# First batch and weights of two stages made in the stage ahead, and smaller signals inside them

## The chip, the core and the metric

The kernel runs on one core of a Trainium2 chip. The metric is the device time of one execution in microseconds. Engines: PE (TensorE, matrix products and transposes), DVE (VectorE), ACT (ScalarE), POOL (GpSimd), SP (SyncE, issues most DMAs). Each runs its own list of instructions in order and waits for the others on semaphores. PSUM is the memory that products are written to, SBUF the memory that everything else works in.

## The reference

Eight sequences of 512 tokens with 256 features go through two layers, each of an attention and a feed-forward part. Every part begins with a layer norm, scaled and shifted by rows made from a conditioning vector, and ends with a gated residual.

```python
x = x + ga * attention(h)          # layer 0: 16 heads of 128, causal, softmax
x = x + gb * experts(h)            # router softmax, best 4 of 128, eight basis products
                                   # mixed by token, shared expert beside them
x = x + ga * gla_block(h)          # layer 1: rmsnorm, linear attention in chunks of 64
                                   # with decay, 8 heads, then rmsnorm and silu FFN
x = x + gb * sparse_ffn(h)         # best 2 of every 4 hidden values kept
```

In the experts `base = silu(x @ w_gate) * (x @ w_up)` has eight blocks of 128 columns, mixed by a matrix `mix` made of the amplitudes; the router decides with what weight. In the linear attention each step of a chunk needs exp of cumulated decays, a state carried from chunk to chunk, a norm of each head, and the gate.

## The kernel before

`build` calls five stages one after the other: `modulation_stage`, `attention_stage`, `moe_stage` (the experts), `gla_stage` (the linear attention with its FFN), `sparse_ffn_stage`. Each is a block of its own: `Alloc.end` closes it, clears its semaphores, and no engine starts the next before all have ended. Between stages the activations go through DRAM (x1, x2, x3), one batch (a sequence, four tiles of 128 tokens) at a time.

All matrix products are in float32 with both operands split into a high and a low half (`fp32r`), as three products (`products`, lines 64 to 66). Weights are therefore split too, each once: a high half by a copy, and a low half by a subtraction (`low`, line 71). In attention POOL does it during batch 0 (`split`). In `moe_stage` and `gla_stage` a `SplitWeights` object loads all weights at the stage's start, ACT makes the high halves, DVE the low ones, POOL the largest of the low ones.

*Attention* loops over 8 batches of 8 pairs of heads. The projections of queries and keys come from `w_qk`, an arena of SBUF from which SP copies each head into `staged` some heads ahead. The place of a pair is "first", "second", "middle", "next" or "last". "next" is the last pair of a batch that has a following batch: PE transposes the normed input of that (line 433), ACT modulates (570), DVE halves (656, 71). Its moments (214 to 219) are made behind pair 1, its norm (224 to 240) ahead of pair 7. Batch 7 ends with "last" and has none of it. For each head DVE adds the mask and finds the top (685), ACT takes exp (595), DVE scales (693, with the reciprocal of 689 once a head), PE transposes (486), multiplies by the values and projects out (508).

*Experts*: for a batch, PE makes router products (`route`), shared products (`shared_up`), then for each of four tiles gate and up (`gate_up`, two halves), into PSUM `gu`. ACT takes silu, DVE multiplies (`base`, line 1272), weighs (1281), POOL adds the eight blocks in a tree (1006, 1008, 1012), PE transposes the result (`turn_mixed`, 1069), and later `down` uses it. `route_tops` to `route_weights` (1187 to 1214) find the best four experts; PE transposes their weights (1046). A batch is normed, modulated and halved (`NormedInput`) while the batch before it is worked on, but batch 0 is so before the loop.

*Linear attention*: two `Lane` objects hold even and odd batches. A step works on one batch (`now`), the FFN of the one before (`back`) and the front of the one to come (`coming`). Each engine's order in a step is written out by hand at the end of its block. The front of a batch: moments and layer norm, scale and shift, squares (ACT 1783), root, `root_norm` (DVE 1944) to `hn`, PE transposes (`inputs`, 1587), ACT `high_half` (1789), DVE `low_half` (1955), low rank, queries and keys, decay logits, values and gates (ACT copies 1822), keys by token (PE 1631). `states` (DVE 2013) carries the state, `outputs` (PE 1674, 1680) uses it, then come the head norm, `project_out`, `add_out` (2048), `second_norm` and the FFN.

## Time and profile before

| | us |
|---|---|
| median of 3 runs | 2724.63 (2723.43 to 2725.63) |
| the profiled execution, time | 2721.51 |
| its span | 2719.9 |
| experts, DVE's first instruction | at 1458.55 |
| linear attention, POOL's first instruction | at 1825.92 |

The page gives each engine's busy time as a share of the span. In the timeline a row is a start, a duration, engine, line, operation, output and inputs, and in brackets how long the engine stood idle before it and what ended that. A wait of one engine matters only if others wait for it in turn. PE at its lower clock takes about twice as long for the same product; the rows of windows show the granted clock as a share of full speed.

### The profile page before, as it was taken

What the parts mean: (1) busy time and instruction counts of PE and PEld (TensorE: products, weight loads), DVE (VectorE), ACT (ScalarE), POOL (GpSimd) and SP (SyncE); (2) the same over time, 40 slices, a digit from 0 to 9 for tenths busy, and PEclk for the clock granted to TensorE, in tenths of its full rate; (3) what the DMA queues carried; (4) which work ended last, traced back from release to release, by engine and by line L of the source; (5) the groups of instructions that cost most, each with busy time, mean ns of one, the idle gap of its engine ahead of it and who ended that gap; (6) DMA issues with size and microseconds to landing.
All of it is one profiled execution on the core that took longest, in us unless ns stands there. A gap on an engine that the chain in (4) does not pass through costs nothing. (4 is left out here: it accounts for less than half of the span.)

```text
span 2719.9 us, 46185 instructions
## 1 busy us (share of the span) xinstructions
PE 2455.8 (90%) x15736; PEld 2135.3 (79%) x15736; DVE 1932.5 (71%) x4694; ACT 1291.8 (47%) x2873; POOL 330.5 (12%) x301
## 2 busy tenths in 40 slices
PE   5999999999999999999995999965999999759997
PEld 3898989989989899898994787853776677548886
DVE  4777767677777777767776777745777766359997
ACT  2555555555555555555553333314555444245552
POOL 4700000000000000000001332322222231110000
PEclk7999999999999999999997999986999999869999
DMA  4412112111121121111112101121010000021111
GB/s 137 145 47 72 47 47 79 46 50 68 46 80 46 47 74 52 72 46 47 70 41 80 34 26 50 42 64 43 29 43 33 30 30 19 18 95 34 51 36 43
DMA packets 82861, 146.68 MB, mean 54 GB/s; under 512 B 6288, under 2 KB 60064, under 8 KB 82096
## 3 DMA queue, kind: packets, MB, share of 16 engines
q1 hardware_dynamic: 80176, 136.76, 14.1%
q0 software_dynamic: 2560, 8.39, 1.0%
q8 instruction: 61, 1.00, 0.2%
q14 instruction: 64, 0.52, 0.1%
HBM read 61.15 MB, written 16.88 MB: 29 GB/s over the span
## 5 line engine op out<-in xcount | busy, mean ns | idle before, releaser
L595 ACT ACTIVATE att_probs<-att_probs,att_neg_top 128x128 f32<-128x128 f32 (+3 forms) x512 | 283.7, 555 | 300.7 <-DVE att_neg_top L685 297.5
L685 DVE CUSTOM_DVE_ANT_0 att_probs<-att_work,keep_causal 128x128 f32<-128x128 f32 (+3 forms) x512 | 229.4, 488 | 111.6 <-PE att_work L66 82.5
L64 PE MATMUL att_proj<-att_hTh,att_staged 128*128 128x512 f32 x512 | 200.7, 392 | 8.5 <-DVE att_hTl L71 7.3
L71 DVE TENSOR_TENSOR att_probs_tl<-att_work,att_probs_th 128x384 fp32r<-128x384 f32 (+1 forms) x384 | 206.1, 592 | 0.8 <-ACT att_probs_th L607 0.8
L66 PE MATMUL att_proj<-att_hTh,att_staged 128*128 128x512 f32 x512 | 201.2, 393 | 0.0
L65 PE MATMUL att_proj<-att_hTl,att_staged 128*128 128x512 f32 x512 | 200.9, 392 | 0.0
L575 ACT ACTIVATE att_qkTh<-att_proj 128x512 fp32r<-128x512 f32 x256 | 148.4, 587 | 86.0 <-PE att_proj L66 86.0
L486 PE MATMUL att_work<-keep_ident,att_probs 128*128 128x128 f32 x1280 | 164.7, 276 | 22.5 <-DVE att_probs L693 22.5
L607 ACT ACTIVATE att_probs_th<-att_work 128x384 fp32r<-128x384 f32 (+1 forms) x384 | 174.1, 533 | 15.6 <-PE att_work L486 15.5
L64 PE MATMUL att_work<-att_qkTh 128*128 128x128 f32 (+3 forms) x512 | 166.1, 324 | 14.0 <-DVE att_qkTl L71 11.8
L71 DVE TENSOR_TENSOR att_qkTl<-att_proj,att_qkTh 128x512 fp32r<-128x512 f32 x256 | 164.9, 682 | 18.2 <-ACT att_qkTh L575 18.2
L693 DVE TENSOR_SCALAR att_probs<-att_probs,att_inv_total 128x128 f32<-128x128 f32 (+3 forms) x512 | 170.4, 397 | 4.5
L793 POOL TENSOR_TENSOR moe_weightsl<-moe_raw,moe_weightsh 128x2048 fp32r<-128x2048 f32 x2 | 9.6, 4824 | 1336.7 <-ACT moe_weightsh L777 1336.7
L65 PE MATMUL att_work<-att_qkTl,att_qkTh 128*128 128x128 f32 (+3 forms) x512 | 166.5, 325 | 0.0
L66 PE MATMUL att_work<-att_qkTh,att_qkTl 128*128 128x128 f32 (+3 forms) x512 | 165.5, 323 | 0.0
L66 PE MATMUL att_z_ps<-att_probs_th,att_vl 128*128 128x512 f32 (+3 forms) x512 | 165.4, 323 | 0.0
L65 PE MATMUL att_z_ps<-att_probs_tl,att_vh 128*128 128x512 f32 (+3 forms) x512 | 164.5, 321 | 0.0
L486 PEld LDWEIGHTS att_work<-keep_ident,att_probs 128*128 128x128 f32 x1280 | 137.6, 140 | 26.8 <-DVE att_probs L693 26.5
L64 PE MATMUL att_z_ps<-att_probs_th,att_vh 128*128 128x512 f32 (+3 forms) x512 | 158.3, 309 | 0.0
L508 PE MATMUL att_o_ps<-att_w_oh,att_zTh 128*128 (+1 forms) x512 | 149.8, 292 | 1.4 <-DVE att_zTl L71 1.4
L64 PE MATMUL att_proj<-att_w_vh,att_hTh 128*128 (+1 forms) x512 | 149.7, 292 | 0.0
L71 DVE TENSOR_TENSOR att_zTl<-att_z_ps,att_zTh 128x512 fp32r<-128x512 f32 x128 | 88.3, 690 | 81.4 <-ACT att_zTh L584 80.6
(350 smaller groups left out, 7255.3 us busy)
## 6 DMA issues: line engine op xcount, KB each, us to landing
att_staged<-att_w_qk SPq DMA_DIRECT2D x128, 512.0 KB, 2.9
att_x_in<-in_x_dram SPq DMA_DIRECT2D x8, 512.0 KB, 5.3
att_raw<-in_wqk_dram POOLq DMA_DIRECT2D x16, 256.0 KB, 3.4
att_x_res<-in_x_dram SPq DMA_DIRECT2D x8, 512.0 KB, 4.7
x<-att_raw SPq DMA_DIRECT2D x8, 512.0 KB, 3.2
moe_x<-x SPq DMA_DIRECT2D x8, 512.0 KB, 5.0
moe_residual<-x SPq DMA_DIRECT2D x8, 512.0 KB, 4.6
x<-moe_y SPq DMA_DIRECT2D x8, 512.0 KB, 3.3
```

Source lines behind the costliest of these rows:

```text
L64: nc.tensor.matmul(out, still[0], moving[0], start=start, stop=False, **kw)
L65: nc.tensor.matmul(out, still[0], moving[1], start=False, stop=False, **kw)
L66: return nc.tensor.matmul(out, still[1], moving[0], start=False, stop=stop, **kw)
L71: return nc.vector.tensor_tensor(out, whole, high.bitcast(F32), ALU.subtract)
L486: mm = nc.tensor.transpose(work[:, bank, c:c + P], probs[:, off[i] + j * P:off[i] + (j + 1) * P], ident[:])
L508: mm = nc.tensor.matmul(o_ps[:, t, :], zT[a][i][:, at], w_o[j][:, bass.ds(h, 1), :].rearrange("p o n -> p (o n)"), start=(first and t % 2 ...
L575: nc.scalar.activation(qkT[0][:, w], proj[:, w], ACT.Copy).then_inc(qk_high.sem, 1)
L595: nc.scalar.activation(row, row, ACT.Exp, bias=neg_top[:, i:i + 1], scale=-1.0, accum_out=total[:, i:i + 1]).then_inc(exp_done.sem, 1)
L607: nc.scalar.activation(probs_t[0][:, lo:hi], work[:, bank, 0:hi - lo], ACT.Copy).then_inc(pt_high.sem, 1)
L685: nc.vector.tensor_tensor_reduce(out=probs[:, off[i]:off[i + 1]], in0=work[:, bank, col:col + n], in1=keep["causal"][:, S - n:S], scale=-s ...
L693: ins = nc.vector.tensor_scalar(row, row, inv_total[:, i:i + 1], None, ALU.mult)
L793: self.nc.gpsimd.tensor_tensor(self.halves[1][:, at], self.raw[:, at], self.halves[0][:, at].bitcast(F32), ALU.subtract).then_inc(self.rea ...
```

## The change

Four things.

1. The experts' weights are one array `moe_w`. At the end of attention's block, POOL fetches it in 12 pieces of 512 columns into `raw` and splits each into the arena that held `w_qk`; a piece waits until the pair that lay there has been staged for the last time. The arena and `first_hT` live on into the next stage (`MoeFront`). Attention's batch 7 gets the place "next": its "following batch" is batch 0 of x1, modulated with the experts' rows. The experts begin with `route(0, 0)`.
2. In the last batch of the experts, SP loads batch 0 of x2, its rows and the first four weights of the linear attention (`GlaFront.load`), DVE norms (t = 1), scales and shifts (t = 2), takes root and norm (end) and makes the low halves of the weights, ACT the high halves and the squares. The linear attention begins with PE's transposes of `hn`.
3. The other weights of the linear attention (`g_o` to `g_down`) are split later, by ACT and DVE only: ACT behind the first `spread_queries`, DVE behind `states` of step 0.
4. Smaller signals: `turn_mixed` of tile 2 goes behind the first half of `shared_up`; `kd` is made first and has its own signal `kd_made`; `hn_done` and `h2_done` count four tiles, `x1_done` two halves; ACT's third copy of values goes behind the squares.

```diff
@@ attention_stage
-            pair(b, PAIRS - 1, "next" if more else "last")
+            pair(b, PAIRS - 1, "next")
...
+                wait_apart(sp, ht_in_psum.sem, ht_in_psum.done(b))
+                if last:
+                    sp.wait_ge(y_stored.sem, y_stored.done(0))
+                following = tokens(io["x1"], 0) if last else tokens(io["x"], b + 1)
+                sp.dma_start(x_in[:], following).then_inc(x_loaded.sem, 16)
...
+            for i, (high, rest) in enumerate(front.pieces):
+                n = 2 + i % 2
+                for a in range(2):
+                    pool.wait_ge(stage_loaded[a].sem, stage_loaded[a].after((B - 1) * PAIRS + front.pair_under(i), 16))
+                pool.wait_ge(raw_loaded[n].sem, raw_loaded[n].after(PAIRS + i // 2, 16))
+                nc.gpsimd.tensor_copy(high, raw[:, n]).then_inc(front.high, 1)
+                pool.wait_ge(front.high, i + 1)
+                nc.gpsimd.tensor_tensor(rest, raw[:, n], high.bitcast(F32), ALU.subtract).then_inc(front.split, 1)
+                if i + 2 < len(front.pieces):
+                    pool.wait_ge(front.split, i + 1)
+                    fetch_expert(i + 2)
@@ class MoeFront
+    def pair_under(self, i):
+        return i * 2 * self.piece // (2 * 4 * KD * P)
@@ moe_stage, PE
-                    if t:
+                    if t and not (t == TILES - 1 and not last):
                         turn_mixed(b, t - 1)
...
-                    shared_up(b + 1, 1 - q, lambda i: base_done.after(b * TILES + TILES - 1, i + 1))
-
-            xin.transpose(pe, 0)
-            pe.wait_ge(w.ready, w.count("router"))
+                    shared_up(b + 1, 1 - q, lambda i: base_done.after(b * TILES + TILES - 1, i + 1),
+                              lambda: turn_mixed(b, TILES - 2))
+
             route(0, 0)
-            pe.wait_ge(w.ready, w.count("sh_up"))
@@ moe_stage, ACT and DVE
+                    if t == 1 and last:
+                        following.w.split_high(act, "gk_w1", "g_vg")
...
+                    if t == 1 and last:
+                        following.normalise(dve)
...
+                        if t == 2 and c == 0 and last:
+                            following.modulate(dve)
...
+                if last:
+                    following.first_norm(dve)
@@ gla_stage, DVE
+                nc.vector.tensor_tensor(ln.kd, ln.Y[:, 1, :], ln.g, ALU.mult).then_inc(ln.kd_made.sem, 1)
                 nc.vector.scalar_tensor_tensor(ln.qe, ln.Y[:, 0, :], hk ** -0.5, ln.eb, ALU.mult, ALU.mult)
                 nc.vector.tensor_tensor(ln.ke, ln.Y[:, 1, :], ln.enb, ALU.mult)
-                nc.vector.tensor_tensor(ln.kd, ln.Y[:, 1, :], ln.g, ALU.mult)
...
+                for h in range(2):
+                    t = slice(2 * h, 2 * h + 2)
+                    nc.vector.tensor_tensor(ln.h0[:, t, :], ln.Yt[:, t, :], ln.pre[:, t, :], ALU.add).then_inc(ln.x1_done.sem, 1)
...
                     states(*now, 1, chunks - 1)
+                    if not back:
+                        w.split_low(dve, "g_o", "g_down")
```

How it moves instructions, at three places. POOL at the end of attention, behind the split of its own last weights (`att_w_ol`); `moef_arena` is the shared arena, `in_moe_w_dram` the experts' weights. After the change:

```order
L443 CAST att_w_oh<-att_raw 128x512
L447 TENSOR_TENSOR att_w_ol<-att_raw,att_w_oh 128x512
L460 DMA att_raw<-in_moe_w_dram 128x512 x2
L470 CAST moef_arena<-att_raw 128x512
L472 TENSOR_TENSOR moef_arena<-att_raw,moef_arena 128x512
L460 DMA att_raw<-in_moe_w_dram 128x512
```

Before, this engine's list ended with the first two rows; now twelve rounds of cast, subtraction and fetch follow.

DVE in step 0 of the linear attention, from the masked scores to the norm of the coming batch (`gla_area` and `glaf_area` hold states and scores, `rms` is the root). Before:

```order
L1993 TENSOR_TENSOR gla_area<-gla_X,gla_tri 128x1024
L2013 SCALAR_TENSOR_TENSOR gla_area<-gla_area,gla_ebl 128x256 x6
L1949 TENSOR_SCALAR gla_rms_v<-gla_sq 128x4
L232 TENSOR_SCALAR gla_rms_root<-gla_rms_v 128x4
L224 TENSOR_TENSOR gla_rms_tmp<-gla_rms_root 128x4
```

And after:

```order
L2117 TENSOR_TENSOR glaf_area<-gla_X,gla_tri 128x1024
L2137 SCALAR_TENSOR_TENSOR glaf_area<-glaf_area,gla_ebl 128x256 x6
L71 TENSOR_TENSOR gla_weightsl<-gla_area,gla_weightsh 128x512
L71 TENSOR_TENSOR gla_weightsl<-gla_area,gla_weightsh 128x1536 x3
L2073 TENSOR_SCALAR glaf_rms_v<-gla_sq 128x4
L232 TENSOR_SCALAR glaf_rms_root<-glaf_rms_v 128x4
```

Four subtractions stand between the states and the root of the coming batch; three of them were POOL's.

PE at the end of an expert batch, from the last gate and up products to the shared products. Before:

```order
L65 MATMUL moe_gu<-moe_weightsl,moe_hTh 128x512
L66 MATMUL moe_gu<-moe_weightsh,moe_hTl 128x512
L1069 MATMUL moe_mixed_ps<-keep_ident,moe_mixed 128x128
L64 MATMUL moe_gu<-moe_hTh,moe_weightsh 128x512
L65 MATMUL moe_gu<-moe_hTl,moe_weightsh 128x512
```

And after, from the end of the first shared half:

```order
L65 MATMUL moe_gu<-moef_first_hTl,moef_arena 128x512
L66 MATMUL moe_gu<-moef_first_hTh,moef_arena 128x512
L1125 MATMUL moe_mixed_ps<-keep_ident,moe_mixed 128x128
L64 MATMUL moe_gu<-moef_first_hTh,moef_arena 128x512
L65 MATMUL moe_gu<-moef_first_hTl,moef_arena 128x512
```

The transpose of the mixed tile stands 12 products later, between the two shared halves.

## Rows read from the trace of the kernel before

**Rows 1.** The page's busy time of PE: us, share of the span, instructions.

```profile
PE 2455.8 (90%) x15736; PEld 2135.3 (79%) x15736; DVE 1932.5 (71%) x4694; ACT 1291.8 (47%) x2873; POOL 330.5 (12%) x301
```

**Rows 2.** Timeline of PE, first transposes of the routes: start, duration, idle in brackets.

```profile
1494.24 0.63 PE L1046 MATMUL moe_route_ps<-keep_ident,moe_rest 128*128 128x128 f32 x4 [1.53 <-DVE moe_rest L1214]
```

**Rows 3.** Windows of PE: stretch, length, busy (count), granted clock, DMA share, GB/s.

```profile
1475.00:1481.00 6.00, 5.38 (x24) 0.50 0.02 6
1728.00:1731.00 3.00, 3.00 (x7) 0.50 0.00 0
```

**Rows 4.** Timeline of DVE at the experts' start, then the scale's DMA (KB, landing).

```profile
1458.55 0.51 DVE L1294 MEMSET moe_probs<- 128x544 f32 x1 [4.62 <-PEq L96]
...
1485.91 0.68 DVE L1187 TENSOR_REDUCE moe_top_logit<-moe_route_ps 128x4 f32<-128x512 f32 x1
...
moe_e_scale<-in_expert_scale_dram SPq DMA_DIRECT2D x1, 0.5 KB, 3.2
```

**Rows 5.** Timeline of DVE, reciprocals of heads 2 and 15, batches 6 and 7.

```profile
1128.92 0.18 DVE L689 RECIPROCAL att_inv_total<-att_total 128x4 f32<-128x4 f32 x1 [0.88 <-ACT att_probs L595]
...
1268.74 0.18 DVE L689 RECIPROCAL att_inv_total<-att_total 128x4 f32<-128x4 f32 x1 [0.88 <-ACT att_probs L595]
...
1302.79 0.18 DVE L689 RECIPROCAL att_inv_total<-att_total 128x4 f32<-128x4 f32 x1 [0.88 <-ACT att_probs L595]
...
1440.72 0.18 DVE L689 RECIPROCAL att_inv_total<-att_total 128x4 f32<-128x4 f32 x1 [0.88 <-ACT att_probs L595]
```

**Rows 6.** Timeline behind head 15, DVE of batches 6 and 7, PE of 7.

```profile
1273.18 1.61 DVE L71 TENSOR_TENSOR att_probs_tl<-att_work,att_probs_th 128x512 fp32r<-128x512 f32 x3
...
1443.59 1.62 DVE L71 TENSOR_TENSOR att_probs_tl<-att_work,att_probs_th 128x512 fp32r<-128x512 f32 x3 [0.78 <-ACT att_probs_th L607]
...
1446.29 0.40 PE L64 MATMUL att_z_ps<-att_probs_th,att_vh 128*128 128x512 f32 x1
```

**Rows 7.** Windows of DVE's line 693, batches 0 and 7, and POOL's timeline in batch 0.

```profile
56.00:146.00 90.00, 18.11 (x35) 0.98 0.39 129
1282.00:1372.00 90.00, 11.48 (x36) 1.00 0.17 66
...
46.10 0.62 POOL L412 CAST att_w_qk<-att_raw 128x512 f32 x1
...
49.77 0.62 POOL L412 CAST att_w_qk<-att_raw 128x512 f32 x1
```

**Rows 8.** Timeline of PE and DVE at the end of an expert batch.

```profile
1727.25 0.33 PE L1069 MATMUL moe_mixed_ps<-keep_ident,moe_mixed 128*128 128x128 f32 x1 [1.50 <-POOL moe_mixed L1012]
1727.86 0.79 PE L64 MATMUL moe_gu<-moe_hTh,moe_weightsh 128*128 128x512 f32 x1 [0.29 <-DVE moe_base L1272]
...
1727.12 1.28 DVE L1272 TENSOR_TENSOR moe_base<-moe_silu,moe_gu 128x512 f32<-128x512 f32 x2 [0.22 <-DVE moe_best_sum L1209]
```

**Rows 9.** Timeline of DVE at the end of the last expert batch.

```profile
1810.16 0.69 DVE L71 TENSOR_TENSOR moe_mixedTl<-moe_mixed_ps,moe_mixedTh 128x512 fp32r<-128x512 f32 x1 [3.94 <-ACT moe_mixedTh L1154]
```

**Rows 10.** Timeline of POOL and PE at the linear attention's start.

```profile
1825.92 0.10 POOL L1518 MEMSET gla_own_head<- 128x4 f32 x1 [16.96 <-POOLq L96]
...
1844.48 1.94 PE L1587 MATMUL gla_X<-keep_ident,gla_area 128*128 128x128 f32 x8 [26.50 <-DVE gla_area L1944]
```

**Rows 11.** Timeline of DVE and PE in step 0 of the linear attention.

```profile
1839.84 1.22 DVE L71 TENSOR_TENSOR gla_weightsl<-gla_area,gla_weightsh 128x1024 fp32r<-128x1024 f32 x1
...
1889.24 1.12 PE L1674 MATMUL gla_Y<-gla_area 128*64 128x256 f32 x4 [8.51 <-DVE gla_area L2013]
...
1891.27 1.14 DVE L1944 TENSOR_SCALAR gla_area<-gla_pre,gla_rms_root 128x256 f32<-128x256 f32 x4
...
1895.04 1.33 PE L1587 MATMUL gla_X<-keep_ident,gla_area 128*128 128x128 f32 x5
```

**Rows 12.** Timeline of ACT in a later step, then PE's waits (total, times, longest).

```profile
1983.07 0.69 ACT L1789 ACTIVATE gla_hTh<-gla_X,gla_norm_cols 128x512 fp32r<-128x512 f32 x1 [0.52 <-PE gla_X L1587]
...
PE gla_X L1587 <- DVE gla_t L1944: 7.9, 6, 6.4
```

More of the change, by code:

```diff
@@ L598, in pair @@
                         v_halves(r)
-                    if not (place in ("next", "last") and a == 1):
+                    if not (place == "next" and a == 1):
                         qk_halves(g + 1)
@@ L696, in pair @@
                         v_halves(r)
-                    if not (place in ("next", "last") and a == 1):
+                    if not (place == "next" and a == 1):
                         qk_halves(g + 1)
@@ L725, in batch @@
                 pair(b, 1, "second")
[L726 to L727 removed]
+                moments(b + 1)
                 with dve.Fori(2, PAIRS - 1) as p:
                     pair(b, p, "middle")
[L730 to L732 removed]
+                normalise(b + 1)
+                pair(b, PAIRS - 1, "next")
                 if more:
@@ L837, in __init__, with pass_first @@
         self.whole_hT = self.xn[:].rearrange("p t d -> p (t d)").rearrange("p (k s) -> p k s", k=KD)
+    def pass_first(self, sp):
+        for s in (self.x_loaded, self.link_n, self.normed, self.in_psum, self.whole, self.ready):
+            sp.sem_inc(s.sem, s.per)
     def tokens(self, b):
@@ L983, in body @@
             def body(b, q, first, last):
-                if not last:
+                if last:
+                    sp.wait_ge(y_stored.sem, y_stored.after(0, 16))
+                    following.load(sp)
+                else:
                     xin.load(sp, b + 1)
```

308 lines of the change are left out of this document (183 added, 125 removed).

## The prediction

> **What bounds the kernel now.** I read the page's busy line first, then PE's longest waits, then the timeline of every engine where the stages meet. TensorE works 90% of the span [rows 1], and in the middle of a stage it hardly waits, so a change pays only where PE stands still: at the two seams. At the seam into the experts it began the first batch's route transposes only at 1494.24 [rows 2], although DVE's first instruction of the stage was at 1458.55 [rows 4]. At the seam into the linear attention POOL's first instruction is at 1825.92 and PE's first transposes are at 1844.48, after 26.50 us of idle [rows 10]. The change moves what fills these two gaps (load, norm, modulation, splitting of weights) into the stage ahead.
>
> **Seam into the experts.** The products of the router no longer wait. PE starts near 1458.7. Its 24 route products took 5.4 us at a granted clock of 0.50, the 1.2 GHz level [rows 3], and PE has been idle since the end of attention, so I take the same: 1464.1. DVE has to make the mixing matrix first: the expert scale lands 3.2 us after its issue [rows 4], with the issue near 1459.5 that is 1462.7, and six small dependent instructions of about 0.2 us (a reciprocal takes 0.18 [rows 5]) end near 1464.0. Neither waits for the other. From the top logits to PE's transposes of the routes it was 1494.24 - 1485.91 = 8.33 us [rows 2, 4], a chain of DVE and ACT that the change leaves alone. New time of the transposes: 1464.15 + 8.3 = 1472.5, **21.7 us earlier**. The 24 shared products end before that, PE pauses again for some 3 us and may run the next tile at the low level; I charge 0.8 (bounds 0 and 1.6). Term: -20.9.
>
> **Price in the last attention batch.** It now takes the path with a next batch: moments, norm, 8 transposes, modulation, halving. Batches 6 and 7 differ in just that. From the reciprocal of head 2 to that of head 15 batch 6 takes 1268.74 - 1128.92 = 139.82 us and batch 7 1440.72 - 1302.79 = 137.93 [rows 5]: +1.9. After head 15, DVE's last low halves of the probabilities end 1273.18 + 1.61 - 1268.74 = 6.05 us behind the reciprocal with a next batch, and 4.49 without; PE takes them 5.57 behind it (1446.29) [rows 6]. So PE waits +0.5. PE's 8 transposes fit into the pause ahead of the probabilities.
> POOL now splits 12 pieces of expert weights here. In batch 0, where POOL split all the time, DVE's 35 scalings of the probabilities averaged 18.11/35 = 0.517 us, and without POOL 11.48/36 = 0.319 [rows 7]: 0.2 us times 36 is 7.1 us in 90 us. A piece took POOL 49.77 - 46.10 = 3.7 us, so 90 us held 24 pieces; 12 pieces cost DVE 3.6 us. DVE has idle time beside PE, so I take +1.0 on the path, bounds 0 and 3.6.
> The Trainium skill, "SBUF — State Buffer", section "SBUF: two separate sides", speaks against this part: VectorE and GpSimd share a port pair as an exclusive lock, and the loser is blocked for the whole instruction. The rows agree in direction, but 0.2 us for each DVE instruction is well under a POOL instruction; blocked for 12 whole pieces the DVE would lose 12 times some 1.9 us, and the sum would be up to 23 us worse.
>
> **Middle of the expert stage.** PE waits 1.50 us for POOL's mixed tile at the end of each batch but the last [rows 8]. The transpose moves behind the first half of the shared products. But those need DVE's product of tile 3, whose first of two instructions starts at 1727.12, and PE begins them at 1727.86, 0.29 us after the transpose [rows 8]. With the transpose gone the same signal still ends the wait. I take 0 for seven batches; below, 7 x 1.5 = 10.5 us gained if the wait went away whole. Behind three of the seven pauses the granted clock was at its low level (one of them in [rows 3]) for some 3.5 us, which a product at half the rate turns into a loss of about 1.6; in all seven it would cost four times that.
> In the last batch DVE gets the norm of the next stage's first batch (5.5 us ahead of tile 1), but its own next-batch work is gone there, and PE has the down products of batch 6 between. At the end DVE stood idle 3.94 us ahead of the last mixed halves [rows 9]; the root and norm of 3.3 us fit in, next to POOL's last tree: +0.5.
>
> **Seam into the linear attention.** PE's transposes come 0.2 us after POOL's start, at 1826.1 instead of 1844.48: **-18.4** [rows 10]. The masks and the three small loads that ACT needs 5.6 us later are issued first now; late by up to 1.6.
> What comes back: the split of the output, gate, up and down weights moves behind the states of step 0, on DVE. 1024 columns take 1.22 us [rows 11], so 1536 take 1.83: three of these and 0.6 for 512 make 6.1 us. Behind them stands the root and norm of the coming batch; it used to begin at 1889.1, with the scaling at 1891.27 [rows 11], 2.2 later, and a first tile of 0.3. PE wants it at 1895.04; it gets it at 1889.1 + 6.1 + 2.5 = 1897.7: +2.6. PE's wait of 8.51 us for the states [rows 11] stays. ACT's 4.7 us of splitting lie in time in which PE and DVE work on scores and states.
>
> **Finer signals in the steps.** Squares start half a sum earlier and go ahead of the third copy of values; the norm frees its tiles one by one. ACT waited 0.52 us for the transposes of the normed rows in a step [rows 12], and its 2.5 us of spread queries bound the rest. I take 0.5 for seven steps, bounds 0 and 0.8: -3.5. The last step has no cover: PE waits 6.4 us for the norm there [rows 12]; half a sum (0.5) and three tiles of the norm (0.8) go: -1.3. Keys by token wait for the values' copy, not for the keys, so the earlier signal of the keys is worth 0.
>
> **Sum.** +1.9 + 0.5 + 1.0 - 20.9 + 0 + 0.5 - 18.4 + 2.6 - 3.5 - 1.3 = -37.6. The profiled execution took 2721.5 us (span 2719.9): 2683.9. It lies 3.1 under the median of the runs; on the median, 2724.6 - 37.6 = **2687 us**. Bounds of the unknown terms alone give 2680 to 2694.
>
> **Rivals.**
> A, less: port and clock give back. POOL costs 3.6, the port's delays reach the expert stage, and the low clock follows all seven pauses (6.4), another 1.6 at the start: 2.6 + 6.4 + 0.8 = 9.8 less gain, 2697. For it: the pause is now 2.4 us in one piece. Against: it fell in only three of seven, and PE absorbed most DVE delay in batch 0.
> B, more: the moved transpose takes the whole 1.5 us per batch: -48, 2676. For it: the wait is named POOL. Against: the 0.29 us behind it [rows 8].
> C, slower: POOL's pieces run late. They overwrite the arena of the query and key weights and may begin only when a pair of the last batch is staged. If they could begin only as attention ends, 12 pieces of 3.7 us would put 44 us ahead of the first expert product: -37.6 + 44 = +6, 2731. It decides once the last piece ends after attention, near 1454. Against: the last two pieces wait for pair 5 of 8, staged a pair ahead, some 80 us before that end.
> The port rule in full is D: 23 us instead of 1, 2709.
>
> **Numbers.** Forecast 0.72, A 0.13, B 0.09, C 0.03, D 0.03. The range 2676 to 2698 takes in A and B and leaves C and D out. About 0.2% (5.4 us) is what a measurement tells from no change: faster 0.96, within it 0.01, slower 0.03.
>
> **What would show it.** Profile after: route products within 0.5 us of the stage's start and route transposes 13 to 14.5 us behind DVE's first instruction; head 2 to head 15 of the last batch near 139.8 to 141; PE's pause before the shared products 2.4 us, ended by DVE, not gone; PE's transposes within 0.5 us of POOL's start in the linear attention; a PE wait of some 2.6 us before the coming rows of step 0, ended by DVE behind a 6 us split. The forecast is wrong if PE waits at either seam for a load or a small signal, or if the batches in the middle of the expert stage change by over 0.5 us each.

## The result and the profile after

The changed kernel takes 2685.5 us (median of 4 runs, 2682.9 to 2688.5) against 2725.1 for the kernel before on the same chip, a ratio of 0.9854 (95% interval 0.9837 to 0.9871), so 1.5% faster. The forecast was 2687. The profiled execution took 2683.0 us where that of before took 2721.5: 38.5 us less, against 37.6 in the sum.

The head of the profile page of the changed kernel (busy time, share of the span, instructions, to be held against [rows 1]; then the granted clock in 40 slices, and the same line of the kernel before):

```profile
span 2681.0 us, 46235 instructions
PE 2448.0 (91%) x15736; PEld 2131.1 (79%) x15736; DVE 1928.6 (72%) x4702; ACT 1283.4 (48%) x2866; POOL 340.8 (13%) x332
PEclk7999999999999999999999999987999999879999
...
PEclk7999999999999999999997999986999999869999
```

TensorE has the same products to do; what went is time in which it stood still. First the seam into the experts, from the timelines of DVE and PE (start, duration, instruction, in brackets the idle time before it and what ended it). They answer to [rows 2 to 4]:

```profile
1462.47 0.51 DVE L1353 MEMSET moe_probs<- 128x544 f32 x1 [4.59 <-PEq L96]
1462.96 0.48 PE L64 MATMUL moe_route_ps<-moef_arena,moef_first_hTh 128*128 128x128 f32 x1 [7.60 <-SPq L893]
1468.38 0.69 DVE L1240 TENSOR_REDUCE moe_top_logit<-moe_route_ps 128x4 f32<-128x512 f32 x1 [1.66 <-PE moe_route_ps L66]
1476.74 0.91 PE L1100 MATMUL moe_route_ps<-keep_ident,moe_rest 128*128 128x128 f32 x4 [1.97 <-DVE moe_rest L1267]
...
1508.04 0.51 PE L64 MATMUL moe_gu<-moe_hTh,moef_arena 128*128 128x512 f32 x1 [2.30 <-DVE moe_base L1327]
1548.32 0.56 PE L64 MATMUL moe_gu<-moef_first_hTh,moef_arena 128*128 128x512 f32 x1 [2.14 <-DVE moe_base L1327]
1589.92 0.80 PE L64 MATMUL moe_gu<-moe_hTh,moef_arena 128*128 128x512 f32 x1 [2.36 <-DVE moe_base L1327]
```

The router's products begin 0.49 us behind the stage's first instruction and the routes' transposes 14.27 us behind it, where it was 35.69. From the top logits to the transposes it is 8.36 us, the chain that the change left alone (8.33). The three rows below the gap are PE's pauses ahead of the shared products: the wait for POOL of [rows 8] is gone from the list and one wait for DVE of 2.1 to 2.4 us stands in its place. The first two lie 40.28 us apart, the second and third 41.60: the clock, more below.

The seam into the linear attention and its first step, PE, POOL and DVE in order of time, against [rows 10, 11]:

```profile
1810.41 0.10 POOL L1649 MEMSET gla_own_head<- 128x4 f32 x1 [16.48 <-POOLq L96]
1810.45 1.94 PE L1716 MATMUL gla_X<-keep_ident,glaf_area 128*128 128x128 f32 x8 [7.29 <-PEq L96]
1854.51 5.69 DVE L71 TENSOR_TENSOR gla_weightsl<-gla_area,gla_weightsh 128x512 fp32r<-128x512 f32 x4
1854.65 1.12 PE L1800 MATMUL gla_Y<-glaf_area 128*64 128x256 f32 x4 [8.82 <-DVE glaf_area L2137]
1862.29 1.14 DVE L2069 TENSOR_SCALAR gla_area<-gla_pre,glaf_rms_root 128x256 f32<-128x256 f32 x4
1862.70 2.12 PE L1716 MATMUL gla_X<-keep_ident,gla_area 128*128 128x128 f32 x8 [2.17 <-DVE gla_area L2069]
```

PE's transposes come with the stage's first instruction instead of 18.56 us behind it. The split of the later weights takes DVE 5.7 us behind the states, and a wait of 2.17 us ahead of the second batch's rows is its price.

The sum, place by place, each between two instructions that both traces have. Of the seven half microseconds that the forecast gave the steps, the table counts one in step 0 and six behind it. "Key transposes" are PE's transposes of the keys of the batch to come, one group in each of the steps 0 to 6.

| from .. to | forecast | measured |
|---|---|---|
| start .. head 0 of the last attention batch | 0 | +1.2 |
| .. first instruction of the experts | +3.4 | +2.7 |
| .. first pause of the experts | -20.9 | -20.2 |
| .. seventh pause | 0 | -0.4 |
| .. end of the expert stage | +0.5 | +1.2 |
| .. first transposes of the linear attention | -18.4 | -18.5 |
| .. key transposes in step 0 | +2.1 | +1.3 |
| .. seven steps | -3.0 | -4.7 |
| .. last step | -1.3 | +0.3 |
| .. end | 0 | -1.8 |

### The profile page after: what moved, and what is told of

Read it like the earlier page. It is cut to its first block and busy times, and to the rows that moved or that the text cites. A ratio compares the mean times of both kernels' runs of the same rounds, so it can differ in the third digit from the quotient of the medians.

```text
span 2681.0 us, 46235 instructions
## 1 busy us (share of the span) xinstructions
PE 2448.0 (91%) x15736; PEld 2131.1 (79%) x15736; DVE 1928.6 (72%) x4702; ACT 1283.4 (48%) x2866; POOL 340.8 (13%) x332
## 5 line engine op out<-in xcount | busy, mean ns | idle before, releaser
L64 PE MATMUL att_proj<-moef_first_hTh,att_staged 128*128 128x512 f32 x512 | 201.4, 393 | 8.9 <-DVE moef_first_hTl L71 6.6
L66 PE MATMUL att_proj<-moef_first_hTh,att_staged 128*128 128x512 f32 x512 | 202.3, 395 | 0.0
L65 PE MATMUL att_proj<-moef_first_hTl,att_staged 128*128 128x512 f32 x512 | 201.9, 394 | 0.0
L470 POOL CAST moef_arena<-att_raw 128x512 fp32r<-128x512 f32 x12 | 7.5, 622 | 1205.0 <-DMA att_staged<-moef_arena 1205.0
L64 PE MATMUL att_proj<-att_w_vh,moef_first_hTh 128*128 (+1 forms) x512 | 149.7, 292 | 0.0
L66 PE MATMUL att_proj<-att_w_vh,moef_first_hTl 128*128 (+1 forms) x512 | 144.7, 283 | 0.0
```

The costliest lines, as they stand in the source:

```text
L64: nc.tensor.matmul(out, still[0], moving[0], start=start, stop=False, **kw)
L65: nc.tensor.matmul(out, still[0], moving[1], start=False, stop=False, **kw)
L66: return nc.tensor.matmul(out, still[1], moving[0], start=False, stop=stop, **kw)
```

## Experiments

Each kernel is the changed one with one edit, unless it says otherwise; each time stands beside runs of the kernel before on the same chip. All intervals of the ratios are about 0.0014 to either side, some 4 us, so differences of 1 or 2 us are read from traces and not from medians.

**The experts' seam alone.** The linear attention is that of the kernel before, and the last expert batch makes nothing ahead.

```diff
-        moe_stage(nc, io, keep, moe_front, gla_front)
-        gla_stage(nc, io, keep, gla_front)
+        moe_stage(nc, io, keep, moe_front)
+        gla_stage(nc, io, keep)    # as before
```

> The changed attention and expert stages with the linear attention of the kernel before, its own weight loads, first norm and coarser signals; the moved transpose stays. Theory (the two seams are independent): the gain up to the linear attention is what the changed kernel's trace shows between the last attention product and that stage's first instruction, 367.4 - 347.9 = 19.4 us, less 2.7 us of price in the last attention batch, so 16 to 17 us under the kernel before, about 2708 us; the linear attention begins about 16.5 us earlier than before and then takes as long as before. Rival (the seams are coupled: the norm and weights of the linear attention, made in the last expert batch, cost time there): then the last expert batch, 41.3 us between its first shared product and its last mixed transpose in the changed kernel, falls to 39.6 us here, and the kernel is at 2706 us or lower.

Measured 2706.9 us, ratio 0.9939 (0.9926 to 0.9953): 17.0 us of gain, as the theory says, and the other 22 or 23 belong to the second seam and the steps. The linear attention began 18.1 us earlier than before and took 3.5 us longer, with a long low spell of the clock in its first step (below). The last batch took 41.24 us from its pause to its last mixed transpose although it made nothing ahead. The rival falls, and so does my reading of the 41.3 us in the changed kernel as a cost of that work: it is the low clock. Where the clock stayed high behind the last pause (the coarse signals, next), the same stretch with the work in it took 39.73, and in the kernel before 39.63.

**Coarse signals.** One signal for the sum and one for a norm, squares behind the third copy.

```diff
-                self.x1_done = m.counted(n + "x1_done", 2)
+                self.x1_done = m.counted(n + "x1_done", 1)
-                self.h2_done = m.counted(n + "h2_done", TILES)
+                self.h2_done = m.counted(n + "h2_done", 1)
```

> The changed kernel with the signals of the linear attention as before: one for the sum, one for each norm, and the squares behind the third copy of values. Theory: each step is 0.6 us longer (60.6 instead of 60.0 us from PE's key transposes to the next), seven of them, and the last one 0.7 us: 4.5 to 5.5 us slower than the changed kernel, 2690 to 2691 us. PE's wait ahead of the transposes of the normed rows in the last step is 6.4 us again instead of 5.1. Rival 1 (the shorter steps are chance, from TensorE's clock): no longer steps, 2685 to 2686 us. Rival 2 (the early signal of the decayed keys, which stays, makes the gain): steps stay at 60.0 us.

Measured 2692.3 us, ratio 0.9887 (0.9872 to 0.9902), 7 us over the changed kernel (9 by the ratios). The key transposes of steps 0 to 6 lie 60.47 us apart instead of 59.96: 0.5 for each step, the size forecast. The three traces with coarse signals (this one, the kernel before, the experts' seam alone) have 60.47 to 60.59, the eleven with fine ones 59.77 to 60.18, and at the same granted clock of 0.986 it is 60.47 against 60.07 (filled pauses). So both rivals fall, but only six steps gain: the seventh takes 47.65 us either way.

In the last step the gain is there too, and the clock hides it. PE's row of the transposes, before, in the changed kernel and with coarse signals:

```profile
2346.23 1.97 PE L1587 MATMUL gla_X<-keep_ident,gla_t 128*128 128x128 f32 x8 [6.42 <-DVE gla_t L1944]
2308.15 2.12 PE L1716 MATMUL gla_X<-keep_ident,gla_t 128*128 128x128 f32 x8 [5.09 <-DVE gla_t L2069]
2318.02 1.97 PE L1717 MATMUL gla_X<-keep_ident,gla_t 128*128 128x128 f32 x8 [6.41 <-DVE gla_t L2071]
```

From the last product ahead of this wait to the first product on the new rows it is 9.2 us in all three traces with coarse signals and 8.0 in all eleven with fine ones. But the 24 products ahead of the wait took 5.49 us in the changed kernel, against 4.83 in the kernel before and 4.48 here, where the clock rose while they ran. Most of what is left of the difference between the two traces (10.1 us) is a low spell of the clock in step 0, whose stretch took 37.2 us here and 31.2 in the changed kernel; more on it below.

**The transpose put back.**

```diff
-                    if t and not (t == TILES - 1 and not last):
+                    if t:
                         turn_mixed(b, t - 1)
```

> The changed kernel with the third mixed tile transposed ahead of the shared products again. Theory (DVE's product of tile 3 ends this wait in any order): PE waits 1.5 us for POOL and 0.3 us for DVE again instead of 2.1 to 2.4 us for DVE, and a batch is as long as now: 2683 to 2688 us, no difference. Rival (the move gains what it takes out of the wait): 7 batches of 0.5 to 1.5 us, 2689 to 2696 us. A second rival, the clock: with the pause in two pieces the granted clock falls behind fewer of the seven pauses than the four in the changed kernel's trace, 1.6 us each, so up to 6 us faster.

Measured 2684.7 us, ratio 0.9858 (0.9843 to 0.9873): no difference. PE's row of the second pause reads again

```profile
1547.07 0.33 PE L1125 MATMUL moe_mixed_ps<-keep_ident,moe_mixed 128*128 128x128 f32 x1 [1.52 <-POOL moe_mixed L1067]
```

and the batches are as long. The moved transpose is worth nothing, as worked out from the 0.29 us behind it in [rows 8]. The clock fell behind four of the seven pauses here too, so the second rival falls as well.

**Later weights split early.** ACT's halves between the copies of the values (not shown in the cut), DVE's in its 7 us of idle ahead of the first scores.

```diff
+            w.split_low(dve, "g_o", "g_up")
             for now, back, coming, later in steps():
...
-                        w.split_low(dve, "g_o", "g_down")
+                        w.split_low(dve, "g_down", "g_down")
```

> The changed kernel with the halves of the output, gate and up weights made in idle time of the first batch of the linear attention: ACT's between its copies of values, DVE's while it waits for the first scores (7 us idle there); only the down weights' low half (1.75 us) stays behind the states. Theory: DVE's root and norm of the second batch start 3.9 us earlier, PE's wait of 2.2 us ahead of their transposes goes, and the step is 2 to 2.5 us shorter: 2683 us against 2685.5. Rival 1 (the wait passes to something else that is ready no earlier, such as the values' products or ACT's squares): 0 to 0.5 us. Rival 2 (ACT's halves between the copies hold up PE's value products and key transposes in the first batch): slower by 0.2 to 1.5 us.

Measured 2685.6 us, ratio 0.9864 (0.9849 to 0.9879): nothing gained. The wait of 2.17 us is gone from the trace, and yet the stretch from the outputs to the next key transposes takes 34.60 us instead of 31.18. The windows of that stretch, of this kernel and then of the changed one (window, length, busy PE, PEld, DVE, ACT, POOL, granted clock, DMA share, GB/s), show why:

```profile
1853.85:1877.85 24.00, 23.32 (x172) 15.11 (x173) 12.45 (x34) 7.76 (x10) 0.00 (x0) 0.50 0.09 28
1877.85:1888.45 10.60, 9.69 (x57) 8.11 (x57) 7.31 (x13) 7.74 (x17) 0.00 (x0) 0.99 0.09 25
```

```profile
1854.65:1866.07 11.42, 9.24 (x90) 6.21 (x90) 9.65 (x21) 1.37 (x2) 0.00 (x0) 0.50 0.00 0
1866.07:1885.83 19.76, 17.82 (x145) 13.07 (x143) 14.18 (x31) 14.03 (x25) 0.00 (x0) 1.00 0.16 52
```

The clock is at its low level, 1.2 GHz, for 24 us behind the start of the outputs here and for 11 there. Of the traces in this study, seven show a short spell (the stretch takes 29.29 us in the kernel before, 31.2 in the changed one and four others, 31.9 in the last kernel below), seven a longer one (33.5 to 37.2).

What the late split costs can be read in pairs with a spell of one kind. PE's transposes of the coming rows stand 5.80 us behind the outputs without the wait and 8.05 with it (8.84 with coarse signals), in every trace. By the key transposes part of these 2.25 us has come back. With the short spell 1.9 are left (kernel before against changed kernel). With the long one 1.35 are left against the split made early (34.60 against 35.94 to 36.0 in three with the wait) and 0.9 against the linear attention of before in the experts' seam alone (35.03); there the wait fell into the spell, and some 2 us less of the work behind it ran at the low level. So the late split costs 0.9 to 1.9, less than its wait of 2.17.

**More POOL in the last attention batch.** Each of its 12 low halves is made four times.

```diff
+                for _ in range(3):
+                    nc.gpsimd.tensor_tensor(rest, raw[:, n], high.bitcast(F32), ALU.subtract)...
```

> The changed kernel, where POOL makes each of the 12 low halves of the expert weights in the last attention batch four times over: 36 more POOL operations of 1.29 us, 46 us more of POOL beside DVE. Theory (a DVE operation is a little longer beside POOL, and DVE has room beside PE): head 2 to head 15 of that batch takes 139.9 us in the changed kernel; with 46 us more of POOL it takes 140 to 141. Rival 1 (DVE's delays go through to the path as I charged them, 0.2 us for each of some three times as many scalings): 143 us, the kernel 3 us slower. Rival 2 (DVE stands still for every whole POOL operation): +20 us and more, 2706 us.

Measured 2697.8 us, ratio 0.9900 (0.9885 to 0.9915). Head 2 to head 15 took 150.90 us (1307.77 to 1458.67), 11 more than in the changed kernel, far past my first two figures. One head's scalings, DVE and POOL side by side:

```profile
1344.78 0.18 DVE L750 RECIPROCAL att_inv_total<-att_total 128x4 f32<-128x4 f32 x1 [0.88 <-ACT att_probs L656]
1344.99 4.43 DVE L754 TENSOR_SCALAR att_probs<-att_probs,att_inv_total 128x128 f32<-128x128 f32 x4
...
1344.31 0.63 POOL L475 CAST moef_arena<-att_raw 128x512 fp32r<-128x512 f32 x1
1345.03 4.12 POOL L478 TENSOR_TENSOR moef_arena<-att_raw,moef_arena 128x512 fp32r<-128x512 f32 x3
```

Four scalings that otherwise take 1.27 us together took 4.43. Three of them met a subtraction of POOL (1.3 us) and took 1.0 to 1.1 us longer each; the fourth fell between two and took its usual 0.34. Between head 2 and head 15 twelve scalings were held up like this, 12.3 us in all, and 11 of it reached the path. So rival 2 had the mechanism but not the size: most of POOL's operations met no scaling. Of the 49 DVE operations that read PSUM beside POOL from head 2 on, such as the masked maximum and the low halves of queries, keys and values, none took over 0.06 us longer than usual. The 0.517 us of [rows 7] was a mean of scalings that met POOL and of others that did not: in that same window six of the kernel before took 1.12 to 1.59 us, and most of the rest 0.3 to 0.5.

**The same POOL work at the scalings.** No work is added; each piece waits for the reciprocal of one more head.

```diff
+                pool.wait_ge(link_h.sem, link_h.after((B - 1) * NH + 2 + i, 1))
                 nc.gpsimd.tensor_copy(high, raw[:, n]).then_inc(front.high, 1)
```

> The changed kernel with the same 12 pieces by POOL in the last attention batch, each held back until the reciprocal of one more head (from head 2 on), so that a copy of 0.6 and a subtraction of 1.3 us run where DVE scales the probabilities. In the changed kernel all 12 pieces fall between the scalings and head 2 to head 15 takes 139.9 us; with POOL's work made longer, four scalings took 4.4 us beside POOL and 1.3 without it, while DVE's operations that read PSUM kept their durations. Theory (a scaling waits for the whole POOL operation that runs): each of 12 heads loses 1.3 to 1.9 us, PE covers 0.1 to 0.3 of it: 150 to 160 us, the kernel 12 to 20 us slower, 2698 to 2705 us. Rival (POOL's mass counts, not its place; my 0.2 us per scaling is the true price): 140 to 143 us, 2685 to 2689 us.

Measured 2688.6 us, ratio 0.9866 (0.9851 to 0.9882); head 2 to head 15 took 145.88 us, 6 more. Both forecasts of that stretch miss (150 to 160 and 140 to 143); the time lies at the upper end of the rival's range. The mechanism is the theory's:

```profile
1338.47 0.18 DVE L742 RECIPROCAL att_inv_total<-att_total 128x4 f32<-128x4 f32 x1 [0.88 <-ACT att_probs L648]
1338.68 2.75 DVE L746 TENSOR_SCALAR att_probs<-att_probs,att_inv_total 128x128 f32<-128x128 f32 x4
```

and 12 heads lose 1.45 us each, 17 us of DVE; but only 6 of them reach PE, as a head's scalings have about 1 us of cover. In the changed kernel the pieces fall elsewhere:

```profile
1304.01 0.18 DVE L741 RECIPROCAL att_inv_total<-att_total 128x4 f32<-128x4 f32 x1 [0.88 <-ACT att_probs L647]
1308.08 0.61 POOL L470 CAST moef_arena<-att_raw 128x512 fp32r<-128x512 f32 x1 [15.32 <-DMA att_staged<-moef_arena]
1311.71 1.28 POOL L472 TENSOR_TENSOR moef_arena<-att_raw,moef_arena 128x512 fp32r<-128x512 f32 x1
1316.44 0.18 DVE L741 RECIPROCAL att_inv_total<-att_total 128x4 f32<-128x4 f32 x1 [0.93 <-ACT att_probs L647]
```

The load of a staged pair releases two pieces, which take 5 us and end before the next head's scalings, in each pair again. Eight of the twelve pieces lie between head 2 and head 15, two ahead of them and two at the end of batch 6; no scaling met any. One DVE operation of the changed kernel did wait, the addition of the residual, which reads two tiles of SBUF:

```profile
1309.37 1.78 DVE L773 TENSOR_TENSOR att_raw<-att_raw,att_x_res 128x1024 f32<-128x1024 f32 x1
```

In the other batches it takes 1.22 us. So POOL's work cost 0.1 us on the path by its place and not because it is cheap.

**Pauses filled.** Eight products of 512 columns whose result nobody uses stand ahead of the wait of each of the seven pauses.

```diff
                 if not last:
+                    pe.wait_ge(y_done.sem, y_done.before(b + 1, 1, back=2))
+                    fill(o_ps..., xin.hT[1 - q][0][:, 0, 0:P], front.part("ex_gate", 0, 512)[0], 8)
                     shared_up(b + 1, 1 - q, ...)
```

> The changed kernel with 8 products of 512 columns, results unused, in each of PE's seven pauses of 2.1 to 2.4 us ahead of the shared products (8 x 0.233 = 1.9 us). Theory (the granted clock falls behind a pause in which PE stands still, by chance in three to five of seven, and costs 1.6 us each time): no low level behind any of the seven, every batch 39.9 to 40.1 us, 6 us faster than the changed kernel: 2678 to 2680 us, and less spread between runs. Rival 1 (the clock falls for another reason, such as the load over the whole batch): batches of 41.5 us as often as before, no gain. Rival 2 (the products run over the end of the pause): every batch 0.3 to 0.6 us longer.

Measured 2680.1 us, ratio 0.9833 (0.9819 to 0.9846), 5.7 us under the changed kernel by the ratios. The expert stage from the first routes' transposes to the last mixed transpose, of the changed kernel and of this one (columns as above):

```profile
1476.74:1793.98 317.24, 296.18 (x1539) 248.65 (x1540) 240.68 (x552) 104.30 (x197) 98.82 (x96) 0.97 0.13 41
```

```profile
1475.33:1784.99 309.66, 301.50 (x1595) 253.43 (x1595) 240.33 (x552) 104.24 (x197) 98.95 (x96) 1.00 0.14 42
```

TensorE does 56 products more and the stage is 7.6 us shorter, 6.1 of it behind the first pause; the rest is a low spell ahead of that pause, which nothing here fills, and which this execution did not have. Behind pauses of 0.3 to 0.5 us the clock never fell, in this trace and in the two below that fill them (21 pauses); behind those of 2.1 to 2.4 us it fell in four of seven in the changed kernel and in four or five of seven in eight other traces, some 1.6 us each. Less spread between executions was expected, and there was more (2675.2 to 2683.6 us against 2682.9 to 2688.5); the profiled one has a long low spell in step 0. PE's list of waits in that stretch of the filled kernel:

```profile
PE moe_mixed_ps L1129 <- POOL moe_mixed L1067: 5.1, 2, 4.2
PE moe_gu L64 <- DVE moe_base L1333: 2.9, 7, 0.5
```

**Stage ends filled.** 22 unused products behind the attention's last one, 20 behind the experts' last one.

```diff
                     project_out(b * NH + NH - 1, 1, NH - 1, False).then_inc(o_done.sem, 1)
+                    fill(work[:, 0, :], zT[1][0][:, 0:P], w_o[0]..., 22)
...
             down(B - 1)
+            fill(gu[:, 0, 0, :], xin.hT[1][0][:, 0, 0:P], front.part("ex_gate", 0, 512)[0], 20)
```

> The changed kernel with 22 unused products of 512 columns behind PE's last one of the attention stage and 20 behind its last one of the expert stage, 5.1 and 4.7 us in gaps of 7.5 and 7.3 us. Theory (the clock is low in a stage's first products because PE stood still before them): the 24 router products take 2.8 instead of 5.2 us and the transposes of the routes come 2.4 us earlier, 11.9 behind DVE's first instruction; in the linear attention the 8 transposes take 1.1 instead of 1.9 us and the logits' copy comes some 3 us earlier; together 3 to 6 us faster, 2680 to 2682 us. Rival 1 (some 2 us of rest that remain at each seam are enough for the fall): no gain, 2685. Rival 2 (PE is later at the barrier than the store of the last rows): each seam longer by up to 2 us.

Measured 2684.5 us, ratio 0.9852 (0.9837 to 0.9867). PE now rests 2.60 instead of 7.60 us at the first seam, and the clock falls all the same 0.9 us into the router's products (window, length, busy PE, granted clock, DMA share, GB/s):

```profile
1455.00:1464.00 9.00, 6.71 (x34) 1.00 0.17 58
1464.50:1470.00 5.50, 5.47 (x27) 0.58 0.55 168
```

The transposes of the routes come 13.48 us behind DVE's first instruction, 0.8 earlier. At the second seam PE rests 2.62 instead of 7.29, and the key transposes of step 0 come 0.4 us earlier. Rival 1 it is, nearly.

**The wait for the states filled.** 22 unused products there, in step 0 of the linear attention.

```diff
                 attention_core(now, back)
+                if not back:
+                    for _ in range(22):
+                        nc.tensor.matmul(lanes[1].X[:, 0, :], lanes[0].hT[0][:, 0, 0:P], ...)
```

> The changed kernel with 22 unused products of 512 columns in PE's wait of 8.8 us for the states of the first batch of the linear attention. Behind this wait the granted clock was low for 9 us in the kernel before and in the changed one, and for 24 us in three other kernels, where the stretch from the outputs to the next key transposes took 34.6 to 37.2 instead of 31.2 us. Theory (the rest itself brings the low level): the outputs begin at the high level and the stretch takes 27 to 28 us: 3.5 us faster than the changed kernel, 8 where it would have had the long low spell, and most of the 5 us between its own two groups of times (2683 and 2688 us) is gone. Rival 1 (the low level has set in before and the products only run at it, 22 x 0.43 = 9.5 us): 0.7 us slower, stretch 31 or 35. Rival 2 (the clock returns while the products run, but DVE's 2.2 us wait ahead of the rows takes what the outputs gain): 1 us faster.

Measured 2686.6 us, ratio 0.9858 (0.9843 to 0.9873): no gain, and none of the three forecasts describes the trace. The products brought the clock up, and it fell again with the outputs:

```profile
1846.00:1855.20 9.20, 6.84 (x31) 4.93 (x23) 9.02 (x10) 1.71 (x8) 7.22 (x3) 0.84 0.00 0
1855.20:1878.20 23.00, 19.68 (x164) 12.29 (x165) 16.31 (x37) 4.71 (x7) 0.00 (x0) 0.51 0.09 30
```

So the low spell there is not only a matter of the 8.8 us wait: 2.36 us of rest were left, and the outputs are small products. The stretch to the key transposes took 35.98 us. What makes this spell short or long stays open.

**The router's products ahead.** They stand behind PE's last product of the attention stage, and their sums stay in a PSUM bank that both stages use.

```diff
                     project_out(b * NH + NH - 1, 1, NH - 1, False).then_inc(o_done.sem, 1)
+                    pe.wait_ge(ht_ready.sem, ht_ready.done(b + 1))
+                    pe.wait_ge(front.split, len(front.pieces))
+                    ...    # the 24 products of route(0, 0), into proj[:, 0]
+                    mm.then_inc(front.logits_done.sem, 1)
...
-            route(0, 0)
             shared_up(0, 0, None)
```

> The changed kernel with the 24 router products of the first expert batch moved behind PE's last product of the attention stage, into 7.6 us in which PE stands still (their sums stay in a PSUM bank that both stages share). Theory (the chain from the top logits to the transposes of the routes sets the start of the experts): the top logits begin with the stage instead of 5.9 us behind DVE's first instruction, and the transposes come 9.0 instead of 14.3 us behind it: 5 us faster, 2680 us, with fast products (2.9 us) before the barrier. Rival 1 (PE is late at the barrier, or the 24 shared products, all at the low level now, 24 x 0.43 = 10.3 us from the stage's start, end after the routes are ready): 3.5 to 4 us faster only. Rival 2 (the mixing matrix, whose loads are only issued in the stage, is late): the coefficients wait and the gain is under 3 us.

Measured 2686.8 us, ratio 0.9860 (0.9844 to 0.9876): no gain. DVE shows what held it, the second rival, though ahead of the top logits and not of the coefficients:

```profile
1466.28 0.17 DVE L1372 TENSOR_TENSOR moe_amp<-moe_amp 128x16 f32<-128x16 f32 x1 [2.48 <-DMA moe_e_scale<-in_expert_scale_dram]
1467.47 0.68 DVE L1249 TENSOR_REDUCE moe_top_logit<-moef_proj 128x4 f32<-128x512 f32 x1
```

DVE makes the mixing matrix first, in program order, and waits for the expert scale. The transposes come 12.54 us behind its first instruction (at 1463.28), 1.7 earlier and not 5, and the profiled run has the long spell of the clock in step 0.

**Four edits together.** The router ahead, the pauses filled, the weights split early, 20 products behind the expert stage; the edits are those shown.

> The changed kernel with four of the edits together: the router's products ahead (forecast 5 us), the seven pauses filled (its trace showed 7.6 us less in the expert stage), the weights' halves made early in the linear attention (2.2 us of PE's wait gone) and 20 unused products behind the last ones of the expert stage (0.5). Theory (they lie at different places and add up; the low spell in the first batch of the linear attention, 9 or 24 us long, stays chance and is worth up to 5): 2685.5 - 5 - 6 - 2 - 0.5 = 2672, between 2669 and 2675 us. Rival (what one gains at a seam the next low spell of the clock takes back): 2676 to 2680 us, no better than the filled pauses alone.

Measured 2678.8 us, ratio 0.9831 (0.9817 to 0.9845). Not additive: it cannot be told from the filled pauses alone (0.9833). The transposes of the routes still wait for DVE:

```profile
1475.68 0.88 PE L1109 MATMUL moef_proj<-keep_ident,moe_rest 128*128 128x128 f32 x3 [5.33 <-DVE moe_rest L1283]
```

They come 13.17 us behind DVE's first instruction, and behind the rest of 5.33 us the clock is low: a product every 0.43 us.

**The mixing matrix behind.** As the last, with the matrix made after the first routes.

```diff
-            link(nc.vector.tensor_tensor(amp[:], amp[:], amp[:], ALU.mult))    # and five more
             route_tops(0, link)
...
             shared_hidden(0)
+            link(nc.vector.tensor_tensor(amp[:], amp[:], amp[:], ALU.mult))    # and five more
```

> The kernel with the four edits together, and the mixing matrix made behind the weights of the first routes and the shared products' hidden values instead of ahead of the top logits, where DVE waited 2.5 us for the expert scale and worked 1.2. Theory (that wait hid the gain of the router's products made ahead: the transposes came 12.5 us behind DVE's first instruction instead of 14.3, not 9): they now come 8.9 to 9.2 behind it, 3.5 us earlier: 2675 to 2676 us, ratio to the kernel before 0.9818. Rival 1 (the 24 shared products at the low level end 7.6 us behind it and the hidden values are the next to be late): 2 to 3 us. Rival 2 (the low spell of the clock behind the transposes grows by as much): no gain, 2679 us.

Measured 2672.2 us (2665.1 to 2674.7), ratio 0.9808 (0.9793 to 0.9822), the fastest of all: 1.9% under the kernel before and, by the ratios, 12.5 us under the changed one. DVE's first instruction is at 1462.08, and

```profile
1462.51 0.63 DVE L1257 TENSOR_REDUCE moe_top_logit<-moef_proj 128x4 f32<-128x512 f32 x1
1470.72 0.55 PE L1109 MATMUL moef_proj<-keep_ident,moe_rest 128*128 128x128 f32 x3 [0.72 <-DVE moe_rest L1284]
```

put the transposes 8.64 us behind it, 4.5 earlier than with the four edits. The rest ahead of them is 0.72 us instead of 5.33, and the low spell behind them is gone too (a product every 0.23 us where it had been 0.43). Together they make the expert stage 5.9 us shorter, of the 6.2 between the two traces; that is why this step gave 6 us where 3.5 were expected.

## Why the prediction was right, point by point

The paths and waits that it named at the two seams are those of the traces. That the sum comes within 1.3 us of the measured spans is in part luck: some terms miss by 1 to 2 us to either side and cancel, as the points below tell.

- **What bounds.** Right: the two seams gave 38.7 us, and the other eight rows of the table come to 0.2 together, of 38.9 between the spans. The experiment with one seam alone gave what that seam was to give, so they are independent.
- **Seam into the experts, -20.9.** Measured -20.2. Route products, transposes (14.27 us against 13.9) and the charge for the low clock (0.8 forecast, 1.2 measured to the first pause) held. Missed: PE did not start with DVE but 0.5 us behind it, when SP's increments were made.
- **Last attention batch, +1.9 and +0.5.** Head 2 to head 15 took 139.93 us (batch 6 of before 139.82, [rows 5]), the last low halves end 6.05 us behind the reciprocal, and PE waits 0.48 us for them. Right.
- **POOL, +1.0 (0 to 3.6).** Measured 0.1, inside the bounds but for another reason than mine. I took a mean over all scalings as what each pays. The experiments show another mechanism: beside a subtraction of POOL (1.3 us) a scaling from SBUF to SBUF took 1.0 to 1.1 us longer, and DVE's operations that read PSUM did not wait. The Trainium skill, "SBUF — State Buffer", section "SBUF: two separate sides", says that the loser of the port pair is blocked for the whole instruction; for these scalings the traces agree. Rival D had the mechanism right and its price wrong, because no piece met a scaling, and even pieces put on the scalings cost 6 us on the path and not 23.
- **Middle, 0.** Measured -0.4; PE's pause 2.1 to 2.4 us, ended by DVE, as foretold; putting the transpose back changed nothing. Rival B falls. Over the six batches between the pauses the mean change is 0.1 us; single ones differ by up to 1.7 to either side, with the clock.
- **End of the experts, +0.5.** Measured +1.2, and 1.65 of its last batch is the low clock behind the seventh pause, which the kernel before did not have in its trace. DVE's work ahead costs 0.1 there.
- **Seam into the linear attention, -18.4.** Measured -18.5.
- **Step 0, +2.6 for the late split.** The split took 5.7 us and not 6.1, the wait was 2.17, and by the key transposes it costs 0.9 to 1.9. This term was oversized. The table's +1.3 stands against 2.6 less one half microsecond of the steps, and holds 1.9 behind the start of the outputs and -0.6 ahead of it.
- **Steps, -3.5.** The runs show 0.4 to 0.5 a step in six steps and nothing in the seventh, so the size was nearly right and the count one too high. Of the 4.7 us measured 3.8 are in the first six steps; the 0.9 of the seventh is not the signals', as that step takes 47.65 us with coarse ones too. The granted clock was 0.96 there, against 0.91 before.
- **Last step, -1.3.** The signals gave 1.2: from the last product ahead of PE's wait to the first on the new rows it is 8.0 us instead of 9.2. The term's size held, but the stretch came out 0.3 longer. The 24 products ahead of the wait took 5.49 us instead of 4.83, and from the first product on the new rows to the end of PE's next wait it was 6.87 instead of 6.03. More of both ran at the low clock, which the forecast did not price.
- **Unforeseen.** The first attention batch was 1.2 us longer, though nothing in it changed but where tiles lie. PE's last wait of the attention stage ends between 1451.6 and 1455.2 in the eleven traces whose code is the same up to there, so this is spread between executions. The -1.8 of the last row, in code that did not change, is not explained.
- **Rival A** had named the low clock behind all seven pauses; it came behind four.
- **Bounds.** The bounds that the prediction gives (0.8 to either side for the clock, 1.0 down and 2.6 up for POOL, 1.6 up for the small loads, 2.1 down and 3.5 up for the steps) add up to 2683 to 2696 and not to 2680 to 2694. The result lies inside either.

The changed kernel's own times lie in two groups, 2683 (two runs) and 2688 (two), mean clock 0.966 and 0.961. The long spell in step 0 would make that difference, but only a run of the first group has a trace, so this is likely and not shown.

## What to carry to other kernels

Look for where the busiest engine stands still at the border of two stages, and make the first load, norm and weights of the next stage in the one before. Then look at what the first product of the new stage still needs in program order on the other engines: here a wait for a small load and the 1.2 us of work behind it, ahead of the chain, let through 1.7 us of a gain that was 5.6 without them. Count a wait of PE not only by its length but also by what the clock does behind it, and where side work of POOL is added, place it between the DVE operations that go from SBUF to SBUF.

## What was unexpected in the hardware

In nine traces with pauses of TensorE of 2.1 to 2.4 us, four or five of the seven pauses were followed by a spell at the low level of 1.2 GHz that cost 1.6 us; in three traces where unused products left 0.3 to 0.5 us of each pause, none was. With 56 such products the stretch behind the first pause was 6.1 us shorter. A DVE scaling from SBUF to SBUF stood still for most of a POOL operation (4 scalings, three of them held up, took 4.43 us instead of 1.27), beside DVE operations on PSUM that lost nothing. And in the first batch of the linear attention the clock stayed low for 9 or 11 us behind the start of the outputs in some executions and for 22 to 25 in others, with 17 in one; filling the wait ahead of it brought the clock up for the wait alone.
